# Second attention and gated layer in one block, with four PSUM banks shared by all stages

## The chip, the cores and the metric

The kernel runs on one core of a Trainium2 chip. The metric is the device time of one execution in microseconds, the median of several runs. Engines are called PE (TensorE), ACT (ScalarE), DVE (VectorE), POOL (GpSimd) and SP (SyncE); PEld is PE's weight load, and a q behind a name (SPq, ACTq, PEq) is that engine's sequencer, which issues DMAs and handles semaphores.

## The reference, cut to what matters

Two transformer layers are applied to x of 16 x 256 x 512 in float32. The first has an attention with 16 heads and a dense layer with GELU. The second, which the change concerns, is

```python
res = x
h = ada_rms(x, time_emb, ln1_w, ln1_tw)
...
x = res + ctx @ Wo.T
res = x
h = ada_rms(x, time_emb, ln2_w, ln2_tw)
mlp = jax.nn.silu(h @ Wg.T) * (h @ Wu.T) @ Wd.T
return res + mlp
```

with 8 query heads and one key and value head of 64, and a gated layer of 2048 hidden columns.

## The kernel before, in words

Four stages follow each other: `attention_l0`, `mlp_l0`, `attention_l1` and `mlp_l1`. Each opens a block (`nc.Block()`), in which every engine has its own program, and closes it again. At the end of a block all engines meet in a barrier; then the stage's semaphores are cleared by POOL and a second barrier follows (`semaphores`, L43 to L54). Programs are unrolled: `body(b)` is called for every batch or block of rows, and engines wait for each other by semaphores alone. Each engine works off its instructions in the order in which they are written, so an instruction that waits holds up all behind it on that engine.

Products are in split precision. A weight arrives as `raw`, ACT rounds it to `high` (`ChunkWeights.round`, L120 to L123) and DVE takes the rest, `low = raw - high` (`rest`, L125 to L128). `split_products` (L95 to L99) then makes three matmuls for each pair of operands. A wait for a piece of weights is a wait for its `low`.

`attention_l1` works on batches of 256 rows. While the last batches are under way, it already prepares the gated layer's first block of 512 rows: it loads, normalises and transposes batches 0 and 1 of its own result x3 (`GatedInput.rows`), and loads and splits the three pieces of `GatedInput.TAKEN`, gate 0, up 0 and gate 1. Its PE program ends with `drain` (L2212 and after), twelve matmuls of the last output projection into `psS[0]` among them; DVE then adds the residual (L2349), and SP stores the two tiles of y (L1942) and waits for the stores (L1970, L1971) before the barrier.

`mlp_l1` goes through the hidden columns in two halves; in each half it runs over 8 blocks of 512 rows and, in a block, over 8 steps `s` of 128 hidden columns. PE's order in a step is gate(s) into `psG`, up(s) into `psU` and, two steps later, down(s), each of 12 matmuls. ACT makes silu of `psG` (L2618) and rounds the product (`high_u`, L2623); DVE multiplies (L2767) and takes the rest (L2769). There is one `psG` and one `psU`, so gate(s+1) waits for silu(s), and up(s+1) for the product of step s. In the first block the 21 weight pieces of the first half that are not in `TAKEN`, of 256 KB each, are issued as DMAs by ACT at the very start of its program, all before ACT does anything else; ACT then rounds the piece of up 1, and only then comes silu(0):

```python
for n in range(len(order)):
    weights.load(act, n)
for n in range(EARLY):
    weights.round(act, n)
over_both_halves(body)
```

The other pieces are rounded by ACT and split by DVE in the step that `PIECES_AT` names. SP loads the identity, stores the first block's `h32` (hidden) and loads the second block's rows (xin) at the same time.

Of the 8 banks of PSUM, `attention_l1` has `psF[0]` to `psF[5]` and `psS[0]`, `psS[1]`; `mlp_l1` has `psT` (two, for transposes), `psG`, `psU` and `psD` (four).

Of the kernel before, what the change touches and what calls it, by code (L numbers as in the profile page):

```python
# [25 lines left out]
P = 128  # L26
# [368 lines left out]
def attention_l0(nc, io, scratch, mods, dense):  # L395

    with ExitStack() as ctx:
# [55 lines left out]
        psF = [pb(f"psF{i}", [P, C]) for i in range(4)]  # L453
# [1038 lines left out]
def mlp_l0(nc, io, scratch, mods, dense, sem, attend):  # L1492
# [6 lines left out]
    with ExitStack() as ctx:  # L1499
# [28 lines left out]
        psT = [pb(f"psT{i}", [P, T]) for i in range(2)]  # L1528
        psU = [pb(f"psU{i}", [P, T]) for i in range(2)]
# [301 lines left out]
def attention_l1(nc, io, scratch, mods, attend, gated, base, sem):  # L1831

    with ExitStack() as ctx:
# [39 lines left out]
        psF = [pb(f"psF{i}", [P, C]) for i in range(6)]  # L1873
# [13 lines left out]
        proj_ready, y_ready = sem("proj"), sem("y_ready")  # L1887
        F_USES = [[("p7", -1), ("p1", 0), ("p4", 0)],
# [36 lines left out]
        with nc.Block() as block:  # L1925
            @block.sync
            def _(sp):
                sp.dma_start(ident[:, :], io["ident"]).then_inc(consts_loaded, 16)

                def load_rope(b):  # L1930
                    wait(sp, sin_ready, (b - 2).count(TB, TB))
                    sp.dma_start(rope[:, b.par, :, :, :].rearrange("p t s f -> p t (s f)"),
                                 scratch["rope"][:, bass.ds(b.value() * TB, TB), :]).then_inc(rope_loaded[b.par], 16)

                def load_back(b):
                    for t in range(TB):
                        wait(sp, y_ready, (b - 1).count(TB, t + 1))
                        sp.dma_start(xres[:, t, :], scratch["x2"][bass.ds(b.value() * L + t * P, P), :]).then_inc(res_loaded[t], 16)

                def store(b, t):  # L1940
                    wait(sp, y_ready, b.count(TB, t + 1))
                    sp.dma_start(scratch["x3"][bass.ds(b.value() * L + t * P, P), :], y[:, t, :]).then_inc(stored[t], 16)  # L1942

                def body(b):
                    if b.value() == B - 2:
                        for i in range(2):
                            for t in range(TB):
                                sp.wait_ge(stored[t], 16 * (i + 1))
                            attend.load(sp, scratch["x3"], b + 2 + i, row=i)
                    if (b - 1).live():  # L1950
                        load_back(b - 1)
                    if (b + 2).live():
                        attend.load(sp, scratch["x2"], b + 2)
                        load_rope(b + 2)
                    if b.value() == B - 1:
                        sp.wait_ge(qb_ready, B * TB)
                        sp.wait_ge(attend.hl_ready, B * 2)
                        sp.wait_ge(rot_ready, B * TB)
                        for n in range(len(gated.TAKEN)):
                            gated.first.load(sp, n)  # L1960
                    if (b - 1).live():
                        store(b - 1, 0)
                        store(b - 1, 1)

                load_rope(At(0, 0))
                load_rope(At(0, 1))
                for n in range(AHEAD, len(weights.order)):
                    weights.load(sp, n)
                over_batches(body, first=0)
                for t in range(TB):  # L1970
                    sp.wait_ge(stored[t], 16 * B)  # L1971

            @block.gpsimd
            def _(pool):
                def root_mean_square(b, t):
                    attend.root(pool, b, t)

                def rotate(b, t):

                    pool.wait_ge(sin_ready, b.count(TB, t + 1))  # L1980
                    wait(pool, t_ready, (b - 2).count(3, 3))
                    for i, op in ((0, ALU.subtract), (1, ALU.add)):
                        pool.tensor_tensor(rot[:, b.par, t, 0:HK, i, :], by_cos[:, t, :, i, :], by_sin[:, t, :, i, :], op)
                        last = pool.tensor_tensor(rot[:, b.par, t, HK:HK + 1, i, :], by_cos[:, t, H1:HK, i, :],
                                                  by_sin[:, t, H1:HK, i, :], op)
                    last.then_inc(rot_ready, 1)

                def normalise_probs(b, h):
                    g, j = h // G, h % G
                    pool.wait_ge(rd_ready, b.count(H1, h + 1))  # L1990
                    p = prob[:, g % 2, j, :, :]
                    pool.tensor_tensor(p, p, rd[:, g % 2, j, :].unsqueeze(2).to_broadcast([P, TB, L]), ALU.mult)\
                        .then_inc(norm_ready, 1)

                def body(b):
                    back = (b - 1).live()
                    now = b.live()
                    front = (b + 1).live()
                    ahead = (b + 2).live(B + 2)
                    if back:  # L2000
                        normalise_probs(b - 1, 6)
                        normalise_probs(b - 1, 7)
                    if ahead:
                        root_mean_square(b + 2, 0)
                    if now:
                        normalise_probs(b, 0)
                        normalise_probs(b, 1)
                        normalise_probs(b, 2)
                    if ahead:
                        root_mean_square(b + 2, 1)  # L2010
                    if front:
                        rotate(b + 1, 0)
                    if now:
                        normalise_probs(b, 3)
                    if front:
                        rotate(b + 1, 1)
                    if now:
                        normalise_probs(b, 4)
                        normalise_probs(b, 5)

                over_batches(body, first=-1)

            @block.scalar
            def _(act):
                def modulate(b, pair):
                    attend.modulate(act, bank_of(f"hT{pair}") if b.value() <= B else LAST_HT[pair], b, pair)
                    if b.live():
                        wait(act, qa_ready, (b - 1).count(TB, TB))
                        wait(act, qb_ready, (b - 1).count(TB, TB))
                    attend.high(act, b, pair)  # L2030

                def take_qa(b, t):
                    act.wait_ge(qa_ready, b.count(TB, t + 1))
                    wait(act, sin_ready, (b - 2).count(TB, t + 1))
                    act.activation(raw[:, b.par, t, 0:NA], bank_of(f"qa{t}")[:, 0:NA], ACT.Copy, scale=SCALE).then_inc(qa_taken, 1)

                def take_qb(b, t):
                    act.wait_ge(qb_ready, b.count(TB, t + 1))
                    wait(act, pv_ready, (b - 2).count(NG, NG))
                    ps = bank_of(f"qb{t}")  # L2040
                    act.activation(raw[:, b.par, t, NA:C], ps[:, 0:C - NA], ACT.Copy, scale=SCALE)
                    act.activation(raw[:, b.par, t, C:NQ], ps[:, C - NA:NA], ACT.Copy).then_inc(qb_taken, 1)

                def take_heads(b, i):

                    act.wait_ge(t_ready, b.count(3, i + 1))
                    wait(act, s_ready, (b - 2).count(NG, NG))
                    n = 1 if i == 2 else 2
                    ps = bank_of(f"t{i}")
                    act.activation(kqT[:, b.par, 2 * i:2 * i + n, :], ps[:, 0:n * L].rearrange("p (i l) -> p i l", i=n), ACT.Copy)\  # L2050
                       .then_inc(t_taken, 1)

                def softmax(b, h):
                    g, j = h // G, h % G
                    act.wait_ge(max_ready, b.count(H1, h + 1))
                    wait(act, p_ready, b.count(H1, h - 3))
                    for qc in range(TB):
                        ins = act.activation(prob[:, g % 2, j, qc, :], psS[j][:, qc, :], ACT.Exp,
                                             bias=nmax[:, g % 2, j, qc:qc + 1], accum_out=den[:, g % 2, j, qc:qc + 1])
                    ins.then_inc(exp_ready, 1)  # L2060
# [11 lines left out]
                def body(b):  # L2072
# [4 lines left out]
                    if back:  # L2077
                        output_high(b - 1, 2)
# [810 lines left out]
```

## Time and profile before

| what | value |
|---|---|
| median of 3 runs | 3031.01 us (3029.83 to 3032.91) |
| the profiled execution's own time | 3035.14 us |
| its span, first to last instruction | 3032.9 us |
| PE busy | 2923.6 us, 96% of the span |
| DVE, ACT, POOL busy | 1353.9, 1311.8, 884.5 us |
| mean granted TensorE clock | 0.984 of full speed |

The profiled execution lies 4.1 us above the median of the runs; the span is 2.2 us shorter than the execution. A time in the trace is counted from the span's start. In a timeline a row gives start, duration, engine, line, operation and tiles (written <- read); in square brackets stands how long the engine was idle before, and what released it. Matmuls overlap in the pipeline, so the pace of PE is read from start to start, not from durations.

### The profile page before, as it was taken

The page shows a single profiled execution, that of the slowest core. Times are in us where ns is not written, and L with a number is a line of the kernel's source. Part 1 is how long each engine was busy: PE and PEld are TensorE (multiplying, and loading weights), DVE is VectorE, ACT ScalarE, POOL GpSimd, SP SyncE. Part 2 cuts the span into 40 slices and gives each one's busy share as a digit, 9 for nine tenths or more (in the row PEclk, how much of TensorE's full clock was granted, in tenths as well). Part 3 has the DMA queues.
Part 4 walks back from the last instruction along what each step waited for, and adds up shares of the span by engine and source line. Part 5 has one row for each costly group of instructions (what it writes and reads, how often), then busy time and mean ns, then how long its engine had stood idle before and what let it go on. Part 6 is the DMA issues. An engine that isn't in the chain of part 4 may idle for free. (4 is left out here: it accounts for less than half of the span.)

```text
span 3032.9 us, 45443 instructions
## 1 busy us (share of the span) xinstructions
PE 2923.6 (96%) x16020; PEld 2352.1 (78%) x16020; DVE 1353.9 (45%) x3644; ACT 1311.8 (43%) x3273; POOL 884.5 (29%) x743
## 2 busy tenths in 40 slices
PE   6899999997999999999899999799999999999999
PEld 4677777775788888888677777588888888888887
DVE  5777777774322222222466666443233332222222
ACT  4787777774433333223366666532222232111111
POOL 3788888883011110111255545300000000000000
PEclk9999999997999999999899999999999999999999
DMA  3011111114211100111211212311111141111111
GB/s 143 26 50 50 50 50 50 37 46 154 101 49 49 49 18 32 49 49 39 87 45 50 64 63 72 132 58 70 56 56 56 56 156 53 63 49 42 42 42 42
DMA packets 90816, 185.39 MB, mean 61 GB/s; under 512 B 10272, under 2 KB 12960, under 8 KB 88160
## 3 DMA queue, kind: packets, MB, share of 16 engines
q1 hardware_dynamic: 83248, 170.58, 16.4%
q10 hardware_dynamic: 7344, 11.92, 1.2%
q8 instruction: 130, 2.13, 0.3%
q14 instruction: 94, 0.77, 0.1%
HBM read 131.01 MB, written 51.45 MB: 60 GB/s over the span
## 5 line engine op out<-in xcount | busy, mean ns | idle before, releaser
L97 PE MATMUL m_psU<-m_hh,m_up_high 128*128 128x512 f32 x1024 | 404.5, 395 | 12.9 <-PEq L54 6.4
L98 PE MATMUL m_psU<-m_hl,m_up_high 128*128 128x512 f32 x1024 | 400.0, 391 | 0.0
L99 PE MATMUL m_psU<-m_hh,m_up_low 128*128 128x512 f32 x1024 | 399.9, 391 | 0.0
L99 PE MATMUL m_psD<-m_down_high,m_ul 128*128 128x512 f32 x1024 | 398.5, 389 | 0.0
L97 PE MATMUL m_psD<-m_down_high,m_uh 128*128 128x512 f32 x1024 | 398.4, 389 | 0.0
L98 PE MATMUL m_psD<-m_down_low,m_uh 128*128 128x512 f32 x1024 | 398.4, 389 | 0.0
L2767 DVE TENSOR_TENSOR m_u<-m_psU,m_gate 128x512 f32<-128x512 f32 x128 | 88.5, 692 | 603.0 <-PE m_psU L99 601.8
L1673 ACT ACTIVATE m_act<-m_psU,m_b 128x512 f32<-128x512 f32 x128 | 88.1, 688 | 447.9 <-PE m_psU L99 447.9
L665 POOL TENSOR_TENSOR a_prob<-a_prob,a_rd 128x512 f32<-128x512 f32 x208 | 233.4, 1141 | 109.6 <-DVE a_rd L1288 108.6
L770 ACT ACTIVATE a_prob<-a_prob,a_nmax 128x256 f32<-128x256 f32 x512 | 253.3, 499 | 26.7 <-DVE a_nmax L1278 26.7
L1774 DVE TENSOR_TENSOR m_ul<-m_act,m_uh 128x512 fp32r<-128x512 f32 x128 | 100.7, 790 | 359.2 <-ACT m_uh L1676 359.2
L97 PE MATMUL a_psF<-a_qkv_high,a_hh 128*128 128x512 f32 (+1 forms) x640 | 244.6, 382 | 15.5 <-PEq L54 7.7
L2618 ACT ACTIVATE m_gate<-m_psG 128x512 f32<-128x512 f32 x128 | 76.5, 598 | 416.0 <-PE m_psG L99 416.0
L2623 ACT ACTIVATE m_uh<-m_u 128x512 fp32r<-128x512 f32 x128 | 80.9, 632 | 372.2 <-DVE m_u L2767 372.2
L97 PEld LDWEIGHTS m_psU<-m_hh,m_up_high 128*128 128x128 f32 x1024 | 193.1, 189 | 58.6 <-DVE m_hl L250 10.7
L99 PE MATMUL a_psF<-a_qkv_high,a_hl 128*128 128x512 f32 (+1 forms) x640 | 231.5, 362 | 0.0
L98 PE MATMUL a_psF<-a_qkv_low,a_hh 128*128 128x512 f32 (+1 forms) x640 | 231.1, 361 | 0.0
L99 PEld LDWEIGHTS m_psU<-m_hh,m_up_low 128*128 128x128 f32 x1024 | 193.1, 189 | 40.8
L98 PEld LDWEIGHTS m_psU<-m_hl,m_up_high 128*128 128x128 f32 x1024 | 193.2, 189 | 39.1
L98 PEld LDWEIGHTS m_psD<-m_down_low,m_uh 128*128 128x128 f32 x1024 | 192.2, 188 | 40.1
L97 PEld LDWEIGHTS m_psD<-m_down_high,m_uh 128*128 128x128 f32 x1024 | 192.2, 188 | 40.0
L99 PEld LDWEIGHTS m_psD<-m_down_high,m_ul 128*128 128x128 f32 x1024 | 192.2, 188 | 39.9
(209 smaller groups left out, 5850.4 us busy)
## 6 DMA issues: line engine op xcount, KB each, us to landing
a_xin<-x SPq DMA_DIRECT2D x34, 512.0 KB, 4.7
a_xres<-x SPq DMA_DIRECT2D x64, 256.0 KB, 4.3
x<-a_y SPq DMA_DIRECT2D x64, 256.0 KB, 2.0
x<-m_y SPq DMA_DIRECT2D x64, 256.0 KB, 2.0
m_xres<-x SPq DMA_DIRECT2D x62, 256.0 KB, 5.3
m_xin<-x SPq DMA_DIRECT2D x60, 256.0 KB, 5.1
hidden<-m_h SPq DMA_DIRECT2D x8, 1024.0 KB, 5.0
x3h<-m_y SPq DMA_DIRECT2D x32, 256.0 KB, 2.2
```

The source lines that it names most:

```text
L97: eng.matmul(out, stat[0], mov[0], start=first, stop=False)
L98: eng.matmul(out, stat[0], mov[1], start=False, stop=False)
L99: return eng.matmul(out, stat[1], mov[0], start=False, stop=last)
L665: pool.tensor_tensor(p, p, rd[:, h % NP, :].unsqueeze(2).to_broadcast([P, TB, L]), ALU.mult)\
L770: ins = act.activation(prob[:, h % NP, qc, :], prob[:, h % NP, qc, :], ACT.Exp, scale=-1.0, bias=nmax[:, h % NP, qc:qc + 1], accum_out=den ...
L1673: act.activation(act32[:, j % 2, :], psU[j % 2][:, :], ACT.Gelu_apprx_tanh, bias=b1[:, j:j + 1]).then_inc(act_ready, 1)
L1774: dve.tensor_tensor(ul[:, j % 4, :], act32[:, j % 2, :], uh[:, j % 4, :].bitcast(F32), ALU.subtract).then_inc(ul_ready, 1)
L2618: act.activation(gate[:, j % 2, :], psG[:, :], ACT.Silu).then_inc(gate_ready, 1)
L2623: act.activation(uh[:, j % 4, :], u32[:, j % 2, :], ACT.Copy).then_inc(uh_ready, 1)
L2767: dve.tensor_tensor(u32[:, j % 2, :], psU[:, :], gate[:, j % 2, :], ALU.mult).then_inc(u32_ready, 1)
```

## The change

`attention_l1` and `mlp_l1` get one block together; the barrier, the wait of SP for the last stores, and the clearing of attention's semaphores between them go. Both sets of semaphores are cleared behind the last stage, one after the other. Four PSUM tiles `kept` are allocated once for all four stages, so that no bank has to be given back between the two stages: they are `psF` in `attention_l0`, `psT` and `psU` in `mlp_l0`, `psF[2:6]` in `attention_l1` (in the order 2, 3, 0, 1), and `psT`, `psG`, `psU` in `mlp_l1`. What the barrier ordered is now ordered by waits: PE's first gate waits for attention's last modulated rows, PE's first downs and SP's first weight loads for the last residual (`rows_ready`), and in the first block DVE's rest of the product for the last stores (`rows_stored`). The 21 weight loads go from ACT to SP: six of them ahead, then the second block's rows and the identity, then the other 15, and then the store of the first block's `h32`. ACT begins with silu(0). The pieces up 1, gate 2, up 2 and down 0 are rounded in step 0, behind `high_u`, and DVE's rests stand ahead of the row statistics in steps 0 and 1.

The diff, without indentation and cut:

```diff
 def two_layers(nc, io, x4):
+        kept = [ctx.enter_context(nc.psum_tensor(f"kept{i}", [P, C], F32)) for i in range(4)]
...
-            attention_l1(nc, io, scratch, mods, attend, gated, top, sem1)
-        mlp_l1(nc, io, scratch, mods, gated)
+            sem2 = until_attention.enter_context(semaphores(nc, "m1"))
+            with nc.Block() as block:
+                attention_l1(nc, io, scratch, mods, attend, gated, top, sem1, kept, block)
+                mlp_l1(nc, io, scratch, mods, gated, attend, sem2, kept, block)
 def attention_l1
-        psF = [pb(f"psF{i}", [P, C]) for i in range(6)]
+        psF = [pb(f"psF{i}", [P, C]) for i in range(2)] + kept[2:4] + kept[0:2]
+        gated.rows_ready, gated.rows_stored = y_ready, stored
-        with nc.Block() as block:
             @block.sync
-                for t in range(TB):
-                    sp.wait_ge(stored[t], 16 * B)
 def mlp_l1
-        psT = [pb(f"psT{i}", [P, T]) for i in range(2)]
-        psG, psU = pb("psG", [P, T]), pb("psU", [P, T])
+        psT, psG, psU = kept[0:2], kept[2], kept[3]
-        EARLY = 1
-        PIECES_AT = {s: [n for n, (key, j, _) in enumerate(order) if n >= EARLY and j == (s if key == "down" else s + 2)] for s in range(NJ)}
+        AHEAD, REST_FIRST = 6, 1
+        PIECES_AT = {s: [n for n, (key, j, _) in enumerate(order) if s == (j if key == "down" else max(j - 2, 0))] for s in range(NJ)}
             @block.sync
+            sp.wait_ge(gated.rows_ready, B * TB)
+            for n in range(AHEAD):
+                weights.load(sp, n)
+            for t in range(TB):
+                sp.wait_ge(gated.rows_stored[t], 16 * B)
+            for t in range(TT):
+                load_front(At(0, 1), t)
                 sp.dma_start(ident[:, :], io["ident"]).then_inc(consts_loaded, 16)
+            for n in range(AHEAD, len(order)):
+                weights.load(sp, n)
             @block.scalar
-                for n in range(len(order)):
-                    weights.load(act, n)
-                for n in range(EARLY):
-                    weights.round(act, n)
             @block.tensor
                 def gate_and_up(b, j):
+                if b.first() and j == 0:
+                    pe.wait_ge(attend.h32_ready, (B + 2) * CC)
+                    pe.wait_ge(attend.hl_ready, (B + 2) * 2)
                 def down(b, j):
                     if b.first():
+                    pe.wait_ge(gated.rows_ready, B * TB)
             @block.vector
                     dve.wait_ge(uh_ready, b.count(NJ, j + 1))
+                if b.first():
+                    for t in range(TB):
+                        dve.wait_ge(gated.rows_stored[t], 16 * B)
                     dve.tensor_tensor(ul[:, j % 4, :], u32[:, j % 2, :], uh[:, j % 4, :].bitcast(F32), ALU.subtract).then_inc(ul_ready, 1)
-                for n in range(EARLY):
-                    weights.rest(dve, n)
```

How the order of instructions moves is shown at three places. The first is PE at the seam of the two stages, before and then in the changed kernel; `kept` stands for `psG` there, and the names behind "waits" are those of whoever held the same semaphore number first, so only their presence says something.

```order
L99 MATMUL a_psS<-a_out_high,a_oTl 128x512
L1925 UNCONDITIONAL_BRANCH
L2669 UNCONDITIONAL_BRANCH [waits barrier_Pool_Activation_PE_DVE_SP_release]
L97 MATMUL m_psG<-m_hh,m_gate_high 128x512
L98 MATMUL m_psG<-m_hl,m_gate_high 128x512
```

```order
L99 MATMUL a_psS<-a_out_high,a_oTl 128x512
L2667 UNCONDITIONAL_BRANCH
L97 MATMUL kept<-m_hh,m_gate_high 128x512 [waits m0_b1_loaded,a0_var,a0_stored1]
L98 MATMUL kept<-m_hl,m_gate_high 128x512
```

The barrier between the drain's last matmul and the first gate's first one has gone; a branch without a wait and three semaphores stand in its place. The second place is ACT at the start of the gated layer, before (the last 6 of its 21 loads are shown) and now.

```order
L118 DMA m_down_raw<-WdT 128x512
L118 DMA m_gate_raw<-WgT 128x512
L118 DMA m_up_raw<-WuT 128x512
L118 DMA m_down_raw<-WdT 128x512 x3
L123 ACTIVATE m_up_high<-m_up_raw 128x512
L2618 ACT_TABLE_LOAD
L2618 ACTIVATE m_gate_26346<-m_psG 128x512
L2623 ACTIVATE m_uh<-m_u_26347 128x512
```

```order
L337 ACTIVATE m_hh<-m_h_18589 128x2x256
L2615 UNCONDITIONAL_BRANCH
L2620 ACT_TABLE_LOAD
L2620 ACTIVATE m_gate_26315<-kept 128x512
L2625 ACTIVATE m_uh<-m_u_26316 128x512
L123 ACTIVATE m_up_high<-m_up_raw 128x512
L123 ACTIVATE m_gate_high<-m_gate_raw 128x512
L123 ACTIVATE m_up_high<-m_up_raw 128x512
L123 ACTIVATE m_down_high<-m_down_raw 128x512
```

The loads are gone from ACT, and the first rounding has moved behind silu(0) and `high_u(0)`. The third place is DVE from attention's last residual on, in the changed kernel.

```order
L2346 TENSOR_TENSOR a_y<-a_psS,a_xres 128x512
L2736 UNCONDITIONAL_BRANCH
L2769 TENSOR_TENSOR m_u_26316<-kept,m_gate_26315 128x512
L2774 TENSOR_TENSOR m_ul<-m_u_26316,m_uh 128x512
L128 TENSOR_TENSOR m_up_low<-m_up_raw,m_up_high 128x512
L128 TENSOR_TENSOR m_gate_low<-m_gate_raw,m_gate_high 128x512
```

Up 1's rest, which stood ahead of the first product before, now stands behind both instructions of it.

## Rows read from the trace of the kernel before

**Rows 1.** The page: busy time, share and instructions of each engine.

```profile
PE 2923.6 (96%) x16020; PEld 2352.1 (78%) x16020; DVE 1353.9 (45%) x3644; ACT 1311.8 (43%) x3273; POOL 884.5 (29%) x743
```

**Rows 2.** Waits of PE: waiting for whom, us in total, times, longest.

```profile
PE m_psG L97 <- ACT m_gate L2618: 7.9, 1, 7.9
...
PE m_psG L97 <- PEq L54: 4.0, 1, 4.0
```

**Rows 3.** Timeline of PE around the seam of the two stages.

```profile
1947.27 0.39 PE L97 MATMUL a_psF<-a_out_high,a_oTh 128*128 128x512 f32 x1
...
1947.95 0.39 PE L97 MATMUL a_psS<-a_out_high,a_oTh 128*128 128x512 f32 x1
...
1948.40 0.39 PE L99 MATMUL a_psS<-a_out_high,a_oTl 128*128 128x512 f32 x1
1952.84 0.77 PE L97 MATMUL m_psG<-m_hh,m_gate_high 128*128 128x512 f32 x1 [4.05 <-PEq L54]
...
1957.93 0.39 PE L97 MATMUL m_psU<-m_hh,m_up_high 128*128 128x512 f32 x1
...
1968.74 0.80 PE L97 MATMUL m_psG<-m_hh,m_gate_high 128*128 128x512 f32 x1 [7.88 <-ACT m_gate L2618]
...
1977.15 0.39 PE L97 MATMUL m_psG<-m_hh,m_gate_high 128*128 128x512 f32 x1
...
1979.87 0.39 PE L97 MATMUL m_psU<-m_hh,m_up_high 128*128 128x512 f32 x1
```

**Rows 4.** Stretches: length, busy PE, PEld, DVE, ACT, POOL (instructions), clock, DMA share, GB/s.

```profile
1952.80:1957.90 5.10, 5.06 (x12) 4.06 (x13) 0.00 (x0) 0.00 (x0) 0.10 (x1) 0.52 0.81 264
...
1968.70:1974.00 5.30, 5.26 (x12) 4.14 (x13) 3.19 (x5) 2.19 (x4) 0.00 (x0) 0.50 1.05 387
```

**Rows 5.** Timeline of ACT around the seam.

```profile
1945.67 0.63 ACT L337 ACTIVATE m_hh<-m_h 128x512 fp32r<-128x512 f32 x1
1952.80 0.37 ACTq L118 DMA_DIRECT2D m_up_raw<-WuT  x1
...
1966.14 0.63 ACT L123 ACTIVATE m_up_high<-m_up_raw 128x512 fp32r<-128x512 f32 x1 [19.84 <-issue]
1966.79 1.28 ACT L2618 ACT_TABLE_LOAD   x1
1968.09 0.60 ACT L2618 ACTIVATE m_gate<-m_psG 128x512 f32<-128x512 f32 x1
1969.44 0.63 ACT L2623 ACTIVATE m_uh<-m_u 128x512 fp32r<-128x512 f32 x1 [0.76 <-DVE m_u L2767]
```

**Rows 6.** Timeline of DVE around the seam.

```profile
1948.83 0.69 DVE L2349 TENSOR_TENSOR a_y<-a_psS,a_xres 128x512 f32<-128x512 f32 x1
...
1968.72 0.69 DVE L2767 TENSOR_TENSOR m_u<-m_psU,m_gate 128x512 f32<-128x512 f32 x1 [1.14 <-ACT m_gate L2618]
1970.10 0.69 DVE L2769 TENSOR_TENSOR m_ul<-m_u,m_uh 128x512 fp32r<-128x512 f32 x1 [0.69 <-ACT m_uh L2623]
1970.71 0.69 DVE L128 TENSOR_TENSOR m_gate_low<-m_gate_raw,m_gate_high 128x512 fp32r<-128x512 f32 x1
```

**Rows 7.** Timeline of SP: the last two stores of attention.

```profile
1948.87 1.00 SPq L1942 DMA_DIRECT2D x<-a_y  x2
```

**Rows 8.** Weight loads (L118), 1900 to 2010 us: duration in ns, and issue to landing.

```profile
L118 SPq DMA_DIRECT2D m_up_raw<-WuT x1: 432/432/432, 1917.9 to 1917.9; - x1
...
DMA to landing us min/median/max: 3.6/8.4/11.5
```

**Rows 9.** Clearing and second barrier: SP's waits (whole span), then L53 and L54 at the seam.

```profile
SPq L54 <- PEq L54: 3.5, 4, 1.0
...
L53 POOLq EVENT_SEMAPHORE_RANGE_CLEAR  x1: 327/327/327, 1952.2 to 1952.2; - x1
...
L54 PEldq EVENT_SEMAPHORE  x1: 51/51/51, 1952.7 to 1952.7; - x1
```

**Rows 10.** The page's DMA queues, instruction fetches: packets, MB, share of 16 engines.

```profile
q8 instruction: 130, 2.13, 0.3%
```

More of the change, by code:

```diff
@@ L451, in attention_l0 @@
         nmax = sb("nmax", [P, NP, TB])
-        psF = [pb(f"psF{i}", [P, C]) for i in range(4)]
+        psF = kept
         psS = [pb(f"psS{i}", [P, TB, L]) for i in range(G)]
@@ L1828, in _, with attention_l1 @@
                 over_blocks(body, 0)
[L1831 removed]
+def attention_l1(nc, io, scratch, mods, attend, gated, base, sem, kept, block):
     with ExitStack() as ctx:
@@ L2436, in mlp_l1 @@
+def mlp_l1(nc, io, scratch, mods, gated, attend, sem, kept, block):
     with ExitStack() as ctx:
@@ new lines, in _, with roots, body @@
+        @block.gpsimd
+        def _(pool):
+            pool.memset(minus_half[:, :], -0.5).then_inc(const_ready, 1)
+            pool.wait_ge(const_ready, 1)
+            def roots(b, _):
+                pool.wait_ge(var_ready, (b - 1).count(1, 1))
+                wait(pool, xn_ready, (b - 2).count(TT, TT))
+                pool.tensor_tensor(rstd[:, :], var[:, :], minus_half[:, :], ALU.pow).then_inc(rstd_ready, 1)
+            def body(b):
+                for s in range(NJ):
+                    pieces(b + 1, s, roots, ROOT_AT)
+            over_both_halves(body)
@@ new lines, in _, with silu, high_u, modulate @@
+        @block.scalar
+        def _(act):
+            def silu(b, j):
+                act.wait_ge(g_ready, b.count(NJ, j + 1))
+                wait(act, u32_ready, b.count(NJ, j - 1))
+                act.activation(gate[:, j % 2, :], psG[:, :], ACT.Silu).then_inc(gate_ready, 1)
+            def high_u(b, j):
+                act.wait_ge(u32_ready, b.count(NJ, j + 1))
+                wait(act, down_ready, b.count(NJ, j - 3))
+                act.activation(uh[:, j % 4, :], u32[:, j % 2, :], ACT.Copy).then_inc(uh_ready, 1)
+            def modulate(b, c):
+                if c == 0:
+                    wait(act, up_ready, (b - 2).count(NJ, NJ))
+                    wait(act, hidden_stored, (b - 1).count(16, 16))
+                act.wait_ge(hT_ready, (b - 1).count(CC, c + 1))
+                wait(act, hl_ready, (b - 2).count(CC, c + 1))
+                for i in range(2):
+                    ins = act.activation(h32[:, c, i * L:(i + 1) * L], psT[c % 2][:, i * L:(i + 1) * L], ACT.Copy,
+                                         scale=mod[:, 2 * b.value() + i, c:c + 1])
+                ins.then_inc(h32_ready, 1)
+                act.wait_ge(h32_ready, (b - 1).count(CC, c + 1))
+                act.activation(hh[:, b.par, c, :], h32[:, c, :], ACT.Copy).then_inc(hh_ready, 1)
+            def high_h(b, c):
+                if c == 0:
+                    act.wait_ge(hidden_loaded, (b - NB).count(16, 16))
+                    act.wait_ge(up_ready, (b - 2).count(NJ, NJ))
+                act.activation(hh[:, b.par, c, :], h32[:, c, :], ACT.Copy).then_inc(hh_ready, 1)
+            def body(b):
+                for s in range(NJ):
+                    if not (b + 1).first():
+                        pieces(b + 1, s, modulate, HT_AT)
+                        hidden_pieces(b + 1, s, high_h)
+                    if b.live(NV):
+                        silu(b, s)
+                        high_u(b, s)
+                    if b.first():
+                        for n in PIECES_AT[s]:
+                            weights.round(act, n)
+                    for key, j in turning(TAKES_AT, b, s):
+                        weights2.round(act, weights2.piece(key, j))
+                    for key, j in turning(LOADS_AT, b, s):
+                        act.wait_ge({"gate": g_ready, "up": up_ready, "down": down_ready}[key], NJ * (NB - 1) + j + 1)
+                        weights2.load(act, weights2.piece(key, j))
+            over_both_halves(body)
@@ L2721, in body @@
-                def body(b):
-                    for s in range(NJ):
-                        pieces(b + 1, s, transposes_h, HT_AT)
-                        if b.live(NV):
-                            gate_and_up(b, s)
-                        bb, j = (b, s - DOWN) if s >= DOWN else (b - 1, NJ + s - DOWN)
-                        if bb.live(NV) and b.value() < NV:
-                            down(bb, j)
-                        if b.value() == NV and s == 0:
-                            last_downs()
@@ new lines, in last_downs, with body @@
+                    last.then_inc(last_down[t], 1)
+            def body(b):
+                for s in range(NJ):
+                    pieces(b + 1, s, transposes_h, HT_AT)
+                    if b.live(NV):
+                        gate_and_up(b, s)
+                    bb, j = (b, s - DOWN) if s >= DOWN else (b - 1, NJ + s - DOWN)
+                    if bb.live(NV) and b.value() < NV:
+                        down(bb, j)
+                    if b.value() == NV and s == 0:
+                        last_downs()
```

1252 lines of the change are left out of this document (597 added, 655 removed).

## The prediction

> **What bounds the kernel now.** I read the page first. PE is busy for 96% of the span and DVE, ACT and POOL for less than half of it [rows 1], so time can come only from stretches in which PE stands still or runs slowly. Second, PE's waits: two of them lie at the seam that the change rebuilds, 4.0 us behind the barrier and 7.9 us behind silu(0) [rows 2]. Third, PE's timeline there, which says more than the waits. The drain's last matmul starts at 1948.40, and gate(2) of the gated layer's first block starts at 1977.15 [rows 3]. From gate(2) on PE runs at an even pace: gate(2) takes from 1977.15 to 1979.87, 2.72 us for 12 matmuls, or 0.2267 us each [rows 3]. At this pace, the next matmul after the drain could start at 1948.63, and the 48 of gate(0), up(0), gate(1) and up(1) would take 10.88 us. They take 1977.15 - 1948.63 = 28.52 us. **17.64 us** are lost at this seam, and that is all that the change can win here.
>
> Where they go: 4.21 us until gate(0) starts at 1952.84; 2.37 us because gate(0) takes 5.09 us; 8.09 us from the end of up(0) (1957.93 + 2.72) to gate(1) at 1968.74; and the last 2.97 us because gate(1) and up(1) take 8.41 us where 5.44 would do [rows 3]. The two slow pieces have one cause: behind each standstill the granted clock is at 0.52 and 0.50 of full speed, the lower of PE's two levels (1.2 instead of 2.4 GHz) [rows 4]. So a standstill of PE costs more than its length.
>
> Fourth, ACT's timeline tells why gate(1) is late. psG is free when silu(0) has read it; gate(0) has delivered by 1957.93, but ACT issues its 21 loads from 1952.80 on, rounds the piece of up 1 only at 1966.14, loads a table for 1.28 us and makes silu(0) from 1968.09 to 1968.69; gate(1) starts 0.05 us later [rows 3, 5].
>
> **The change, part by part.**
>
> *The barrier goes.* PE's first gate now has a branch and three semaphores ahead. The latest of what it waits for is the rest of the first block's last rows, which DVE makes before the residuals of 1948.15 and 1948.83, so before PE is through with the drain; it costs nothing. gate(0) starts at 1948.63: -4.21 us. With PE not standing still, the clock stays up: -2.37 us.
>
> For the branch, the nearest row: in the kernel before PE is released from the second barrier at 1952.7 (a row of 0.05 us), goes through such a branch, and has its first matmul at 1952.84 [rows 3, 9]. I take nothing for it; from above I price a fetch of instructions. The page has 130 packets in 0.3% of the time of 16 engines: 0.003 x 3032.9 x 16 / 130 = 1.1 us each [rows 10]; with a way through memory like that of the shortest weight load, 3.6 us [rows 8], the branch could cost up to 3.6 us.
>
> The Trainium skill, in "Runtime: NRT & Kernel Launch", section "Instruction fetch mechanics", speaks against the change here: instructions are fetched ahead in sequence only, and "a taken branch whose target isn't in the current 2-page window forces a DMA fetch". By it, the sum would be worse by one fetch on PE if the new branch's target lay far away, and unchanged if it is the next instruction; the row of 1952.84, right behind such a branch, is on the side of the latter.
>
> *ACT's loads go.* ACT is through with attention at 1946.30 (1945.67 + 0.63). The table load waits for no semaphore, so its 1.28 us lie in ACT's free time from there to gate(0)'s end at about 1951.5; if it came only then, silu(0) would still be done by 1951.5 + 1.28 + 0.60 = 1953.4 [rows 5], ahead of the end of up(0) at 1948.63 + 24 x 0.2267 = 1954.07. gate(1) follows without a gap: -8.09 us, and again no slow clock: -2.97 us.
>
> *The rounding of up 1 moves behind step 0's product.* This is the new wait. up(0)'s last matmul starts at 1953.84 and lasts 0.39, to 1954.23 [rows 3]. Then, with the distances of rows 5 and 6: DVE's product from 1954.3, ACT's `high_u` behind it (0.72 later), DVE's `ul` 1.38 after the product's start, and the rest of up 1 0.61 after that, from 1956.3 to 1957.0 (1970.71 against 1970.10 and 1968.72 [rows 6]). ACT's rounding (0.63) follows `high_u` (0.63 [rows 5]) and is done at 1956.3, in time. up(1) could start at 1948.63 + 36 x 0.2267 = 1956.79, so PE waits 0.3 us, and I add 0.1 for starting again: **+0.4 us**. What is queued behind on DVE, the rests of gate 2, up 2 and down 0 at 0.61 us each, is done at 1958.9; gate(2) needs its piece at 1959.9. On ACT, silu(1) stands behind four roundings and ends at about 1958.3; gate(2) waits for it and is later.
>
> *The loads go to SP.* SP's last store of attention ends at 1949.87 [rows 7]; then the six loads at 0.43 us each [rows 8]. ACT asks for the piece of up 1 at 1955.6, so any landing up to 5.7 us after its issue is hidden. Loads in this stretch landed after 3.6 us at best, 8.4 in the middle and 11.5 at worst [rows 8]. I take 3.6, as that is the case nearest: the piece is the first of its queue, with no large transfer ahead. The other ends are the first rival. After the six, PE needs one piece of each kind in 8.2 us (36 matmuls), 0.77 MB, where 387 GB/s moved 3.2 MB in that time [rows 4]: no later wait. The store of `h32` now comes behind all loads, 25 transfers or 6.5 MB, which is 17 us at that rate, so at about 1967; who waits for it is ACT's first modulation in step 6, two steps of 5.4 and four of 8.2 us after 1948.6, at about 1992.
>
> *DVE's wait for the last stores* ahead of `ul` holds up all behind it, the rest of up 1 first. The stores are issued by 1949.87 and `ul` comes at 1955.7: 5.8 us for landing. Before, the whole way from the stores through two barriers to the new block took 2.9 us (1949.87 to 1952.80 [rows 5, 7]). Nothing.
>
> *The end.* Two sets of semaphores are cleared behind the last stage, each with a barrier; one of them is new there. SP waited 3.5 us for such second barriers in four places, at most 1.0 and 0.9 in the mean, a clearing of 0.33 us among it [rows 9]: **+0.9 us**, bounds 0.5 and 1.0. The pair that goes in the middle is in the 4.21 us already.
>
> *The banks* are renamed one to one; nothing else reads or writes. Nothing.
>
> **Sum:** -17.64 + 0.4 + 0.9 = **-16.3 us**. The profiled execution would go from 3035.14 to 3018.8 (its span from 3032.9 to 3016.6). It lies 4.1 us above the median of the runs; from that median, 3031.01, I forecast **3014.7 us**.
>
> **The rivals.**
>
> *Up 1 lands late.* The piece is now issued 2.9 us earlier than before (1949.9, not 1952.80), but is needed 17 us earlier than it was used. With 8.4 us it lands at 1958.3; rounded and split (0.63 + 0.69), it lets up(1) start at 1959.6, after 2.8 us of standstill, with up to 2.4 us of slow clock behind it: -17.64 + 0.9 + 2.8 to 5.2, so 3017.1 to 3019.5. With 11.5 us: up(1) at 1962.7, 5.9 + 2.4 us: 3022.6. For it: the engines were at a share of 1.05 when such loads were slow [rows 4]. Against: that was with 20 loads and two of SP's kinds in flight; here only two stores are ahead.
>
> *The branch costs a fetch.* 1.1 to 3.6 us of standstill at 1948.6: 3015.8 to 3018.3, up to 3020.7 if the clock falls. For and against: see above; this is the rule of "Instruction fetch mechanics" in the Trainium skill.
>
> *The new banks cost attention time; slower.* In all 16 batches of the second attention four of the six `psF` tiles change their bank. If PE, ACT and DVE got in each other's way there, the gain of 16.3 us would be gone from 1.02 us per batch on, and at 2 us per batch the kernel would take 3014.7 + 32 = 3047 us. Against: matmuls in `psF` and in `psS` have the same 0.39 us in the drain, back to back with those of the other bank [rows 3], and a renaming keeps who shares a bank with whom.
>
> *The change does not do what it says:* another wait holds the first gate, or loads stall beyond 14 us, and the gain falls under 6 us. The order of instructions shows none on PE.
>
> **How the numbers follow.** My forecast gets 0.80, the late landing 0.09, the branch 0.05, no effect 0.03, banks 0.03. The first three are all faster by over 0.2% (6.1 us, about what a measurement of this kernel can tell from no change), so faster 0.94, same 0.03, slower 0.03. The range begins at the full 17.64 with 0.5 added at the end (3013.9), less half of the spread of the runs shown, 1.5 us: 3012.4, rounded to 3012.0. Above, it takes in the middle of the late landings and most of the branch: 3020.0.
>
> **What would show it.** Right: PE's timeline has no gap at the seam but one below 0.5 us ahead of up(1); the clock is at 1.00 all through; from the drain's last matmul to gate(2) it takes 11.3 to 11.6 us; ACT's table load lies before gate(0)'s end; a second clearing stands at the very end. Wrong: a gap of 2 us or more ahead of up(1) with ACT's rounding waiting for a DMA; a gap ahead of gate(0) without a releaser; attention's batches longer than before; weight pieces that PE waits for in steps 2 to 7.

## The result, and the profile after

The changed kernel takes **3010.68 us** (median of four executions, 3008.62 to 3013.55); the kernel before, the three executions that the forecast counted from and one more, 3031.96 us (3029.83 to 3033.74). The ratio is 0.9934 [0.9922, 0.9946], that is 16.4 to 23.6 us less. The forecast was 3014.7 us in a range of 3012.0 to 3020.0: the direction was right, and the time lies 1.3 us below the range. The profiled execution took 3008.62 us, its span 3006.7 us, against 3035.14 and 3032.9 before.

The page's busy times of the engines, after:

```profile
PE 2911.0 (97%) x16020; PEld 2343.8 (78%) x16020; DVE 1355.0 (45%) x3644; ACT 1310.9 (44%) x3273; POOL 883.1 (29%) x743
```

The same number of instructions as in [rows 1]; PE is busy 12.6 us less; the two slow pieces of the seam were 2.37 + 2.97 = 5.3 of them. PE's waits from 1930 to 2010 us (waiting for whom, us in total, times, longest), after:

```profile
PE kept L2675 <- DVE m_xn L2758: 0.4, 1, 0.4
PE kept L2194 <- ACT a_pT L2062: 0.3, 1, 0.3
PE kept L97 <- DVE m_up_low L128: 0.2, 1, 0.2
```

The 7.9 and 4.0 us of [rows 2] are gone, and nothing of their size has come. PE's timeline around the seam, after:

```profile
1939.77 0.39 PE L99 MATMUL a_psS<-a_out_high,a_oTl 128*128 128x512 f32 x1
1939.99 0.39 PE L97 MATMUL kept<-m_hh,m_gate_high 128*128 128x512 f32 x1
...
1942.71 0.39 PE L97 MATMUL kept<-m_hh,m_up_high 128*128 128x512 f32 x1
...
1945.43 0.39 PE L97 MATMUL kept<-m_hh,m_gate_high 128*128 128x512 f32 x1
...
1948.56 0.47 PE L97 MATMUL kept<-m_hh,m_up_high 128*128 128x512 f32 x1 [0.25 <-DVE m_up_low L128]
...
1951.37 0.39 PE L97 MATMUL kept<-m_hh,m_gate_high 128*128 128x512 f32 x1
```

The drain's last matmul starts at 1939.77, gate(0) 0.22 us behind it at the even pace, then up(0), gate(1), up(1) and gate(2). From the drain's last matmul to gate(2) it takes 11.60 us; before it was 1977.15 - 1948.40 = 28.75 [rows 3]. The seam has won **17.15 us**; 17.64 - 0.4 = 17.24 was forecast. The stretches of this seam, after (columns as in [rows 4]):

```profile
1940.00:1945.00 5.00, 5.00 (x24) 4.14 (x23) 0.88 (x2) 0.60 (x1) 0.00 (x0) 1.00 0.75 231
1945.00:1951.40 6.40, 6.15 (x28) 4.81 (x27) 3.79 (x6) 3.20 (x6) 0.00 (x0) 1.00 0.97 308
```

The granted clock stays at 1.00 (2.4 GHz) where [rows 4] had 0.52 and 0.50. ACT's timeline there, after:

```profile
1937.04 0.63 ACT L337 ACTIVATE m_hh<-m_h 128x512 fp32r<-128x512 f32 x1
1937.68 1.28 ACT L2620 ACT_TABLE_LOAD   x1
1942.91 0.60 ACT L2620 ACTIVATE m_gate<-kept 128x512 f32<-128x512 f32 x1 [3.94 <-PE kept L99]
1946.46 0.63 ACT L2625 ACTIVATE m_uh<-m_u 128x512 fp32r<-128x512 f32 x1 [2.95 <-DVE m_u L2769]
1946.99 0.61 ACT L123 ACTIVATE m_up_high<-m_up_raw 128x512 fp32r<-128x512 f32 x1
```

The table load follows attention's last `hh` at once, and silu(0) waits for PE where PE had waited for it [rows 5]. The rounding of up 1 comes behind `high_u`, does not wait for its load, and DVE's rest of it lets up(1) start 0.25 us late.

The end, after: SP's waits of the last 17 us (us in total, times, longest).

```profile
SPq L2597 <- DMA x<-m_y: 1.6, 2, 1.3
SPq L54 <- PEq L54: 1.6, 2, 0.9
```

And the instructions of the line that clears (duration in ns, first and last start):

```profile
L53 POOLq EVENT_SEMAPHORE_RANGE_CLEAR  x2: 327/415/503, 3005.1 to 3006.1; - x2
```

Two barriers and two clearings, where the kernel before had one of each there and SP waited 0.9 us.

**Where the 26.2 us between the two profiled spans came from**, by starts of matmuls in both timelines: 17.15 us at the seam; 7.17 us in the second attention (from its first QKV matmul to the drain's last: 455.56 after, 462.73 before); 1.46 us ahead of it; 0.41 us behind the last matmul. From gate(2) to the last matmul it took 1049.95 and 1049.96 us, the same. So the 7.17 us were what no step of the prediction knew of, and five of the eight runs below ask about them.

### The profile page after: what moved, and what is told of

Read it like the earlier page. It is cut to its first block, busy times and chain, and to the rows that moved or that the text cites. A ratio compares the mean times of both kernels' runs of the same rounds, so it can differ in the third digit from the quotient of the medians.

```text
span 3006.7 us, 45440 instructions
## 1 busy us (share of the span) xinstructions
PE 2911.0 (97%) x16020; PEld 2343.8 (78%) x16020; DVE 1355.0 (45%) x3644; ACT 1310.9 (44%) x3273; POOL 883.1 (29%) x743
## 4 chain that ended last, share of the span: by engine, by line
PE 49%; DVE 1%; issue 0%; POOL 0%; ACT 0%; DVEq 0%
PE kept L97 10%; PE kept L99 10%; PE kept L98 10%; PE m_psD L99 4%; PE m_psD L97 4%; PE m_psD L98 4%; PE a_psS L2173 2%; PE kept L2194 2%; PE kept L2183 1%; PE a_psF L2183 1%; PE kept L2162 1%; PE a_psF L2194 0%; PE kept L2675 0%; PE kept L323 0%; DVE a_nmax L2323 0%
## 5 line engine op out<-in xcount | busy, mean ns | idle before, releaser
L97 PE MATMUL kept<-m_hh,m_up_high 128*128 128x512 f32 x1024 | 404.2, 395 | 14.5 <-PEq L54 6.6
L99 PE MATMUL kept<-m_hh,m_up_low 128*128 128x512 f32 x1024 | 399.8, 390 | 0.0
L98 PE MATMUL kept<-m_hl,m_up_high 128*128 128x512 f32 x1024 | 399.6, 390 | 0.0
L2769 DVE TENSOR_TENSOR m_u<-kept,m_gate 128x512 f32<-128x512 f32 x128 | 88.5, 692 | 603.2 <-PE kept L99 603.2
L97 PE MATMUL kept<-a_qkv_high,a_hh 128*128 128x512 f32 (+1 forms) x640 | 244.1, 381 | 16.2 <-PEq L54 8.4
L97 PEld LDWEIGHTS kept<-m_hh,m_up_high 128*128 128x128 f32 x1024 | 193.0, 189 | 60.0 <-DVE m_hl L250 10.6
L99 PE MATMUL kept<-a_qkv_high,a_hl 128*128 128x512 f32 (+1 forms) x640 | 231.4, 362 | 0.0
L98 PE MATMUL kept<-a_qkv_low,a_hh 128*128 128x512 f32 (+1 forms) x640 | 231.1, 361 | 0.0
L99 PEld LDWEIGHTS kept<-m_hh,m_up_low 128*128 128x128 f32 x1024 | 192.8, 188 | 40.6
L98 PEld LDWEIGHTS kept<-m_hl,m_up_high 128*128 128x128 f32 x1024 | 193.2, 189 | 38.8
```

What stands on the lines that cost most here:

```text
L97: eng.matmul(out, stat[0], mov[0], start=first, stop=False)
L98: eng.matmul(out, stat[0], mov[1], start=False, stop=False)
L99: return eng.matmul(out, stat[1], mov[0], start=False, stop=last)
L2769: dve.tensor_tensor(u32[:, j % 2, :], psU[:, :], gate[:, j % 2, :], ALU.mult).then_inc(u32_ready, 1)
```

## The experiments

Theory: the seam gives what the prediction says, and the rest is scatter of the second attention from one execution to the next. Rival: the new banks make the second attention faster. Then the seam's two parts, each alone, and one feared wait put in. Each run's times stand beside those of the kernel before on the same chip; in the first four runs this took 3029.45 us (17 executions, **3023.11 to 3034.83**), in the last four 3027.41 (20 executions, 3023.29 to 3033.66).

**The changed kernel again** (no edit).

> The changed kernel once more, unchanged, timed in five rounds against the kernel before, with a second profile. In the first pair of profiles 17.2 us of the gain lie at the seam of the two stages, and some 8.6 us in stretches that the change does not touch, 6.5 of them in the second attention, where PE's waits of no shown releaser ahead of L2194 (L2197 before) went from 7.4 to 3.4 us. Theory A (only the seam is worth anything; the rest is scatter of when DMAs land, above all of a_xin, for which DVE waits): 15.5 to 18.5 us faster than before over five rounds, and the second profile has another sum of those waits, anywhere from 3 to 8 us. Theory B (the new banks save time in the second attention): 20 to 22 us faster, and the waits ahead of L2194 at about 3.4 us again.

Measured: 3011.29 us (six executions, 3009.65 to 3019.40), ratio 0.9950 [0.9938, 0.9962], so 11.5 to 18.8 us. The forecast gain of 16.3 us lies in this interval, and 0.1 us outside the first one. The seam takes 11.61 us again, but the second attention 457.84.

**The changed kernel with the banks of before.**

```diff
-        psF = [pb(f"psF{i}", [P, C]) for i in range(2)] + kept[2:4] + kept[0:2]
+        psF = kept + [pb(f"psF{i}", [P, C]) for i in range(2)]
```

> The changed kernel with the second attention's six psF tiles in the banks that they had before (kept[0:4] are psF[0:4]); psT is then where psF[0] and psF[1] were, psG and psU stay where psF[2] and psF[3] are. Theory A (banks are indifferent): as a_again within 1.5 us. Theory B (the new banks save some 5 us in the second attention): 4 to 6 us slower than a_again.

Measured: 3012.50 us (3008.19 to 3015.71), ratio 0.9950 [0.9938, 0.9962], the same interval as without the edit. Its profiled execution had an attention of 463.60 us, the longest of all, at a seam of 11.61.

**The kernel before with the new banks.**

```diff
-        psF = [pb(f"psF{i}", [P, C]) for i in range(6)]
+        bank = [pb(f"psF{i}", [P, C]) for i in range(6)]
+        psF = [bank[i] for i in (4, 5, 2, 3, 0, 1)]
```

> The kernel before with nothing changed but the banks of the second attention's psF tiles, which are those of the changed kernel (order 4, 5, 2, 3, 0, 1). Theory A: as before within 1.5 us. Theory B: 4 to 6 us faster than before.

Measured: 3029.53 us (11 executions), ratio 1.0004 [0.9994, 1.0014], so from 1.8 us less to 4.2 us more, where the rival wanted 4 to 6 us less. The banks are worth nothing that can be measured, in either kernel, so the rival falls. What makes the second attention differ then? In the kernel before, DVE and PE at one such place:

```profile
1813.34 0.69 DVE L299 BATCH_NORM_STATS2 a_stats<-a_xin 128x6 f32<-128x512 f32 x1 [4.28 <-DMA a_xin<-x]
...
1814.85 0.41 DVE L2341 TENSOR_TENSOR a_oTl<-a_psF,a_oTh 128x256 fp32r<-128x256 f32 x1
...
1815.37 1.08 PE L2197 MATMUL a_psF<-a_pT,a_raw 128*64 128x256 f32 x8 [2.49 <-issue]
```

DVE stands for 4.28 us at the rows of a later batch, which the DMA has not landed yet; behind it on DVE waits `oTl` of the batch at hand, and then PE starts its next values 2.49 us late. The profile names no releaser for this wait and books it as "issue". In this attention, the load of 512 KB landed 4.0 to 7.0 us after its issue (median 5.0).

**Both kernels with that load one batch earlier**, so that it has a whole batch more to land:

```diff
+                if b.first():
+                    attend.load(sp, scratch["x2"], b + 2)
                 if (b + 2).live():
-                    attend.load(sp, scratch["x2"], b + 2)
                     load_rope(b + 2)
+                if (b + 3).live():
+                    attend.load(sp, scratch["x2"], b + 3)
```

In the changed kernel:

> The changed kernel with the second attention's loads of x2 rows (a_xin) issued by SP one batch earlier, ahead of the two stores of y instead of behind them. It takes away what DVE's first statistics of a batch wait for. Theory A (the scatter and the waits ahead of L2194 come from the landing of a_xin, which holds up DVE's rest of o2 behind the statistics, and so PE): DVE's wait for a_xin falls from 28 us to under 3, PE's waits of no shown releaser ahead of L2194 fall below 1 us, and the time is 2 to 5 us below a_again. Theory B: the waits stay at about 3.4 us and the time is a_again's.

Measured: **3007.98 us** (3003.63 to 3010.21), ratio 0.9932 [0.9920, 0.9944] to the kernel before: the best version of all, 3.3 us below the changed kernel by the medians of one session, though the two intervals overlap a little.

In the kernel before:

> The kernel before with the second attention's loads of x2 rows one batch earlier, as in a_xin. Theory A (landing of a_xin is a cost of its own, the same in both kernels): 2 to 5 us faster than before, PE's waits of no shown releaser ahead of the values' matmuls below 1 us. Rival (a_xin's gain in the changed kernel was scatter): as before.

Measured: 3020.69 us (10 executions, 3016.13 to 3028.21), ratio 0.9979 [0.9969, 0.9990]: 3.0 to 9.4 us less, by the medians 6.7, above the 2 to 5 expected. DVE's waits for this load from 1490 to 1930 us, before, and in the kernel before with the edit:

```profile
DVE a_stats L299 <- DMA a_xin<-x: 32.1, 13, 4.3
```

```profile
DVE a_stats L299 <- DMA a_xin<-x: 0.5, 1, 0.5
```

In both edited kernels PE has no wait of "issue" left in attention. So the waits are shown to come from this load. A second part shows in the clock. Two stretches, 22.2 and 20 us long, that begin 16.8 us behind the first QKV matmul of the second attention, before:

```profile
1502.47:1524.67 22.20, 18.48 (x130) 14.26 (x126) 18.14 (x38) 15.77 (x51) 14.49 (x17) 0.96 0.03 8
1524.67:1544.67 20.00, 19.28 (x122) 15.25 (x122) 10.67 (x30) 10.74 (x36) 8.33 (x11) 0.84 0.00 1
```

and after:

```profile
1501.01:1523.21 22.20, 18.36 (x130) 14.27 (x126) 18.26 (x38) 15.86 (x51) 14.60 (x17) 0.98 0.03 11
1523.21:1543.21 20.00, 19.39 (x138) 15.85 (x139) 13.36 (x36) 13.39 (x46) 9.57 (x13) 1.00 0.00 1
```

With the same work around it, the clock fell in one execution and not in the other. What it lost is (1 - clock) x length, summed over both stretches: 0.04 x 22.2 + 0.16 x 20 = 4.1 us before, 0.4 us after. All ten profiled executions (us):

| kernel | second attention | waits of "issue" | lost by the clock | remainder |
|---|---|---|---|---|
| before | 462.73 | 7.4 | 4.1 | 451.2 |
| before, new banks | 460.04 | 5.7 | 2.9 | 451.4 |
| before, loads by SP (below) | 459.69 | 4.9 | 2.9 | 451.9 |
| before, load earlier | 451.44 | 0 | 0.4 | 451.0 |
| after | 455.56 | 3.4 | 0.4 | 451.8 |
| after again | 457.84 | 4.3 | 0.4 | 453.1 |
| after, banks of before | 463.60 | 7.4 | 2.9 | 453.3 |
| after, loads by ACT (below) | 456.13 | 4.1 | 0.4 | 451.6 |
| after, wait for the stores (below) | 457.38 | 5.8 | 0 | 451.6 |
| after, load earlier | 454.40 | 0 | 4.3 | 450.1 |

The two columns take a spread of 12.2 us down to 3.2. The longest attention belongs to a kernel with the change.

The clock's column covers those two stretches alone. In "after again" the clock was at 0.58 from 1809 to 1813 us, and in "after, banks of before" at 0.57 from 1618 to 1622, behind a wait of "issue" each time (1.8 and 2.3 us): 1.7 us more lost in each. Their remainders are then 451.4 and 451.6, and all ten lie within 1.8 us. A third place shows that a fall isn't settled by the standstill ahead of it. Late in this attention PE stands still for 2.02 us in all ten executions; behind it the clock stayed at 1.00 in seven and fell in three. PE's row, and the 4 us ahead and behind, in "after" and then in "after, wait for the stores":

```profile
1912.75 1.14 PE L2173 MATMUL a_psS<-a_kqT 64*128 64x256 f32 x8 [2.02 <-ACT a_prob L2055]
1908.75:1912.75 4.00, 1.99 (x16) 0.94 (x13) 3.06 (x9) 2.46 (x11) 0.00 (x0) 1.00 0.93 287
1912.75:1916.75 4.00, 3.14 (x24) 2.04 (x25) 3.89 (x13) 1.74 (x7) 2.60 (x3) 1.00 0.18 68
```

```profile
1911.83 2.08 PE L2173 MATMUL a_psS<-a_kqT 64*128 64x256 f32 x8 [2.02 <-ACT a_prob L2055]
1907.83:1911.83 4.00, 1.98 (x17) 0.94 (x13) 3.07 (x9) 2.47 (x10) 0.00 (x0) 0.99 0.91 316
1911.83:1915.83 4.00, 4.00 (x19) 2.33 (x20) 3.73 (x12) 1.36 (x5) 2.60 (x3) 0.58 0.10 39
```

It cost at most 0.6 us there, since the waits that follow in "after" (0.86 and 0.48 us) take up part of it. The early fall came in three of the four profiles without the change and in two of the six with it; the later ones came in five of the six with it and in none without. Ten executions are too few to say whether the kernel has a part in this, and why the clock fell in some of them only is left open.

**The loads moved to SP, the barrier kept** (kernel before).

```diff
+                for n in range(6):
+                    weights.load(sp, n)
                 sp.dma_start(ident[:, :], io["ident"]).then_inc(consts_loaded, 16)
...
-                    if ahead and half_of(b + 1) == 0 and not (b + 1).first():
+                    if ahead and half_of(b + 1) == 0 and (b + 1).value() > 1:
...
+                for t in range(TT):
+                    load_front(At(0, 1), t)
+                for n in range(6, len(order)):
+                    weights.load(sp, n)
                 over_both_halves(body)
...
-                for n in range(len(order)):
-                    weights.load(act, n)
```

> The kernel before with one part of the change alone: SP issues the 21 weight loads (six first, then identity, hidden rows' neighbours xin, then the rest; the store of the first block's h32 last); ACT keeps its early rounding of up 1, and the barrier stays. Theory A (seam as worked out: 4.2 + 2.4 us belong to the barrier and its slow clock, 8.1 + 3.0 to ACT's loads ahead of silu(0)): gate(0) still starts some 4.2 us late at 0.52 of the clock, gate(1) follows up(0) with less than 1 us of wait, and the time is 10 to 11.5 us below before. Rival (loads from either engine cost the same, since the transfers themselves hold gate(1)): within 2 us of before.

Measured: 3014.67 us (four executions, 3013.86 to 3016.99), ratio 0.9956 [0.9939, 0.9973]. The seam takes 18.00 us. PE there:

```profile
1941.01 0.39 PE L99 MATMUL a_psS<-a_out_high,a_oTl 128*128 128x512 f32 x1
1945.45 0.76 PE L97 MATMUL m_psG<-m_hh,m_gate_high 128*128 128x512 f32 x1 [4.05 <-PEq L54]
...
1953.57 0.39 PE L97 MATMUL m_psG<-m_hh,m_gate_high 128*128 128x512 f32 x1
...
1959.01 0.39 PE L97 MATMUL m_psG<-m_hh,m_gate_high 128*128 128x512 f32 x1
```

Only the barrier's standstill is left, with the slow piece behind it (gate(0) and up(0) take 8.12 us instead of 5.44); gate(1) and gate(2) follow on time. The loads alone are worth 28.75 - 18.00 = 10.75 us at the seam (8.09 + 2.97 = 11.06 forecast); the whole time is 8.2 to 18.5 us less by the ratio. The step from here to the changed kernel is 18.00 - 11.60 = 6.40 us. It holds two things: standstill and slow piece go, 4.21 + 2.68 = 6.89 us (4.21 + 2.37 = 6.58 forecast), and the moved rounding of up 1, which this run doesn't have, takes 0.5 back.

**The barrier gone, the loads kept on ACT** (changed kernel; both of SP's load loops are taken out).

```diff
-            for n in range(AHEAD):
-                weights.load(sp, n)
...
-            for n in range(AHEAD, len(order)):
-                weights.load(sp, n)
...
+            act.wait_ge(gated.rows_ready, B * TB)
+            for n in range(len(order)):
+                weights.load(act, n)
```

> The changed kernel with the 21 weight loads back on ACT, at the start of its part of the gated layer and ahead of silu(0), with the wait for the last residual in front; no barrier. Theory A: gate(0) and up(0) run on without a gap; ACT issues for some 13 us from the last residual on, so gate(1) starts 8 to 10 us after the end of up(0), with a slow clock behind it that costs 2.5 to 3 us more: 11 to 13 us slower than the changed kernel, 4 to 7 us faster than before. Rival (the barrier alone was the cost): within 3 us of the changed kernel.

Measured: 3025.44 us (10 executions), ratio 0.9994 [0.9985, 1.0003], so from 4.5 us less to 0.9 us more than before, where 4 to 7 us less were expected. ACT, then PE:

```profile
1939.88 0.35 ACTq L118 DMA_DIRECT2D m_up_raw<-WuT  x1
...
1950.31 5.78 ACTq L118 DMA_DIRECT2D m_down_raw<-WdT  x3
1956.12 1.28 ACT L2616 ACT_TABLE_LOAD   x1 [19.51 <-issue]
1957.41 0.60 ACT L2616 ACTIVATE m_gate<-kept 128x512 f32<-128x512 f32 x1
```

```profile
1938.73 0.39 PE L99 MATMUL a_psS<-a_out_high,a_oTl 128*128 128x512 f32 x1
1938.95 0.39 PE L97 MATMUL kept<-m_hh,m_gate_high 128*128 128x512 f32 x1
...
1958.06 0.80 PE L97 MATMUL kept<-m_hh,m_gate_high 128*128 128x512 f32 x1 [13.51 <-ACT m_gate L2616]
```

gate(0) starts without a pause, and PE stands 13.51 us ahead of gate(1) instead. The expectation had too short a standstill. Against the 8.09 us of the kernel before, three things add up: ACT's first load now comes 0.93 us behind gate(0)'s start (0.04 ahead of it before); the 21 loads keep ACT for 16.2 us where it was 13.3 (1952.80 to 1966.14 [rows 5]); and PE, at the full clock, is through with gate(0) 2.4 us sooner, so it stands the longer. Only the rounding of up 1, 0.65 us, no longer lies ahead of silu(0). The seam takes 26.23 us (gate(2) starts at 1964.96): the barrier alone is worth 28.75 - 26.23 = 2.52 us. So the two parts do not add: the loads' 10.75 us come alone, the 6.40 only once ACT is free.

**PE's first gate also waits until the last rows are stored** (changed kernel), as a barrier would make it.

```diff
+                    for t in range(TB):
+                        pe.wait_ge(gated.rows_stored[t], 16 * B)
```

> The changed kernel with PE's first gate also waiting for the last stores of attention (what the barrier waited for, without the barrier). Theory A: PE stands still for some 3 us (the stores landed 3.2 us after the drain's last matmul in the changed kernel), gate(0) then runs at about half of the clock for some microseconds if the clock falls after so short a standstill: 3 to 6 us slower than the changed kernel. Rival (a standstill costs its own length alone): 2.5 to 3.5 us slower, all matmuls of gate(0) at 0.23 us.

Measured: 3014.73 us (3010.70 to 3019.68), ratio 0.9957 [0.9942, 0.9972], 8.5 to 17.6 us less than the kernel before. PE there, and the stretch of the gate:

```profile
1939.13 0.39 PE L99 MATMUL a_psS<-a_out_high,a_oTl 128*128 128x512 f32 x1
1942.62 0.77 PE L97 MATMUL kept<-m_hh,m_gate_high 128*128 128x512 f32 x1 [3.11 <-DMA x<-a_y]
...
1946.98 0.40 PE L97 MATMUL kept<-m_hh,m_up_high 128*128 128x512 f32 x1
```

```profile
1942.60:1947.00 4.40, 4.38 (x13) 3.51 (x14) 0.00 (x0) 0.00 (x0) 0.00 (x0) 0.62 0.99 295
```

The seam takes 16.53 us (gate(2) starts at 1955.66), 4.93 more than in the changed kernel: 3.27 us until gate(0) starts and 1.64 because it takes 4.36 us instead of 2.72. So a wait for the two stores alone costs 4.93 us, where the whole barrier, this wait in it, cost 6.89.

## Why the prediction was right, and where it was wrong

**Right: the sum of the seam.** "17.64 us are lost at this seam", less 0.4 for up(1): 17.15 measured. In the four profiles with this seam (after, again, with the banks of before, with the load earlier) it is 11.60 to 11.62, the upper edge of the 11.3 to 11.6 that stood as the mark. Both slow pieces went with their standstills, as the clock of 1.00 shows.

**Right: the new wait.** Up(1) was said to come 0.4 us late; the wait is 0.25, and from gate(1) to gate(2) it takes 5.94 us instead of 5.44, 0.5 lost. The first rival (up 1 lands late) did not come: weight loads of this stretch landed after 3.2 us at best, 6.3 in the middle and 8.3 at worst, and ACT's rounding of up 1 waits for no load, 5.7 us after the issue of its piece (1941.28 to 1946.99). One later piece, of down, holds ACT up for 0.24 us (1954.29) and PE not at all.

**Right: the branch is free.** gate(0) follows the drain's last matmul by 0.22 us, the pace of matmuls in one block. The Trainium skill, in "Runtime: NRT & Kernel Launch", section "Instruction fetch mechanics", says that a taken branch to a target out of the fetched window stalls for a DMA fetch. No such stall shows on PE here, so either the target lay within the window or its fetch was hidden, and no run here tells which.

**Right: the banks cost nothing** that can be measured: 1.0004 [0.9994, 1.0014] for the kernel before with them alone, where the rival had 16.3 us and more.

**About right: the end.** +0.9 us was taken for the second clearing and barrier. SP's waits for barriers grew by 0.7 us. From the last matmul on the span is even 0.41 us shorter, because SP waited 1.6 instead of 2.8 us for the last stores to land, which the change does not touch.

**Wrong: the range's lower end, and the base.** Seam and end come to -17.15 + 0.7 = -16.4 us against -16.3 forecast. The step that failed is the last one of the numbers: "less half of the spread of the runs shown, 1.5 us". It took three executions, 3029.83 to 3032.91, for the kernel's whole scatter. Over 17 and over 20 later executions the kernel before spread over 11.7 and 10.4 us, and their medians, 3029.45 and 3027.41, lie 1.6 and 3.6 us below the 3031.01 from which the forecast counted. Nor was it one lucky result: of ten executions of the changed kernel, the result's four and six later, seven lie below 3012.0, at a median of 3011.1.

How the 4.0 us by which the forecast was too high divide is not shown. By the later medians the base was 1.6 to 3.6 us too high, and the rest is scatter. Beside the result itself the kernel before stood at 3031.96, with three of its four executions those of the base, and there the gain was 21.3 us, of which the seam and the end explain 16.4.

What the runs do show is where it scatters: PE's waits behind a late load in the second attention (0 to 7.4 us) and falls of the clock, above all near its start (0 to 4.3 us). The two stages ahead of it scatter as well: its first QKV matmul starts between 1480.31 and 1485.67 in the ten profiles, and no run asks why. Two of these could be seen in the trace of before, as PE's "issue" waits of up to 2.5 us in attention and a clock of 0.84 in one stretch. That its profiled execution was 4.1 us above the median was a hint: 3035.14 us is more than any of the 41 other executions of that kernel took. A low end of 3031.01 - 16.3 - 6 = 3008.7, with half of the larger spread, which was known only afterwards, would have held the result.

## What to carry to other kernels

At a seam between stages, add up what PE loses against its own even pace from the last matmul of one to a point where the pace is even again: standstills, slow pieces and late releases are then in one number, and here it came out within 0.1 us. Moving loads off an engine that computes and removing a barrier were worth 10.75 and 6.40 us in this order, but with the barrier first it was worth only 2.52: PE then stood behind ACT's loads instead. So ask of each wait what stands right behind it. Before a range is given from a few executions, look for waits on DMAs and for falls of the clock elsewhere in the trace that another execution may not have. Here they made up most of the 12.2 us by which the second attention differed among ten profiles, against a gain of 16.

## What the runs showed of the hardware that was not expected

What the lower clock costs behind a standstill does not go by the standstill's length. By starts of matmuls at the seam, PE lost 1.7 us behind a standstill of 3.3 us (wait for the stores), 2.4 to 2.8 behind 4.2 us (the four profiles with the barrier), 1.8 behind 7.6 us (before, load earlier), 3.0 behind 8.1 us (before), 2.9 behind 8.2 us (before, new banks) and 1.5 behind 13.7 us (ACT's loads).

A short standstill may or may not bring the clock down: behind the same 2.02 us, at the same place, it stayed at 1.00 in seven profiles and fell in three.

Issuing a DMA has no fixed price for the engine that issues it: most of the 21 loads of 256 KB took 0.45 to 0.5 us of ACT each, but one 1.64 and the last three 5.78 together (ACT's loads).
